# A scan and feed-forward layer on eight cores: earlier x loads, a one-instruction residual and a shorter tree top

### What is the reference?

```python
def attn(x, W_m, v_vec, W_proj, out_scale):      # x here is layernorm(x)
    xn = x * rsqrt(mean(x * x) + EPS_RMS)
    M = (xn @ W_m.T).reshape(B, T, k, 2, 2)      # T = 2048, k = 256
    M = M / max(frobenius_norm(M), 1e-6)
    S = prefix products over T: S[t] = M[t] @ M[t-1] @ ... @ M[0]
    h = (S @ v_vec).reshape(B, T, 2 * k)
    return x + out_scale * (h @ W_proj.T)

def ffn(x, W1, W2, W3, bias):                    # x here is layernorm(x)
    return tanh(x @ W1 @ W2 @ W3 + bias)

x = x + attn(layernorm(x))
x = x + ffn(layernorm(x))
```

### What was edited?

All of the first eight x tiles are asked for at the start, three of them into the memory of the tree's nodes (`xe`); tiles 8 to 12 follow as the first five are normalised. GpSimd asks for the projection weights (wpx, scaleb) right after the scan weights, and for w1t as soon as the bias rows are made, no longer after the fold; VectorE folds them before the first sum of squares. The residual, until now scaled and shifted by ScalarE and then added by VectorE, becomes one VectorE instruction, and its shift goes into the last addition. The variances' small VectorE instructions move into ScalarE's activations. The tree stops at level 7, whose four steps are applied one after the other, and `between` now also fills levels 2 and 3. The tanh results get four buffers instead of one, and the last additions of chunks 0 and 1 move behind and into other work.

```diff
--- before.py
+++ after.py
@@ -143,10 +146,17 @@
             off, n = 1024 - (2048 >> (lv - 1)), 2048 >> lv
             return states[:, off:off + n].rearrange("p (c n) -> p c n", c=2)
 
+        def x1(j):
+            if j < XR:
+                return xr[:, j, :]
+            if j < 8:
+                return xe[:, j - XR, :]
+            return xr[:, (j - 8) % XR, :]
+
         def sem(name):
...
         def wait_full(e, q):
@@ -191,8 +199,8 @@
 
         def sync_program(e):
             def load_x(j):
-                e.dma_start(out=xr[:, j % XR, :],
-                            in_=x_d[128 * j:128 * (j + 1), :]).then_inc(x_in[j % XR], 16)
+                e.dma_start(out=x1(j),
+                            in_=x_d[128 * j:128 * (j + 1), :]).then_inc(x_in[j], 16)
 
             def load_x2(c):
                 for k in range(4):
@@ -213,11 +221,11 @@
                     e.dma_start(out=y_d[128 * j:128 * (j + 1), :],
                                 in_=x2[c][:, k, :]).then_inc(y_out, 16)
 
-            for j in range(XR):
+            for j in range(8):
                 load_x(j)
-            for j in range(NT - XR):
-                e.wait_ge(xn_ready, j + 1)
-                load_x(j + XR)
+            for j in range(8, NT):
+                e.wait_ge(xn_ready, j - 7 if j < 8 + XR else j - XR + 1)
+                load_x(j)
             wait_full(e, pair("w23", 0, 7))
             load_x2(0)
             e.wait_ge(xn_ready, NT)
...
@@ -243,12 +251,11 @@
             for ei in range(4):
                 e.dma_start(out=weh[:, 2 * ei:2 * ei + 2, :, :],
                             in_=ws_d[:, 2 * ei:2 * ei + 2, :, :]).then_inc(wm_in[ei], 16)
+            e.dma_start(out=wpx, in_=wp_d).then_inc(wp_in, 16)
+            e.dma_start(out=scaleb, in_=sb_d).then_inc(wp_in, 16)
             e.dma_start(out=w3, in_=w3_d).then_inc(w3_in, 16)
             e.dma_start(out=w2t, in_=w2_d).then_inc(w2_in, 16)
             e.wait_ge(bias_rows, 3)
-            e.dma_start(out=wpx, in_=wp_d).then_inc(wp_in, 16)
-            e.dma_start(out=scaleb, in_=sb_d).then_inc(wp_in, 16)
-            e.wait_ge(folded, 4)
             e.dma_start(out=w1t, in_=w1_d).then_inc(w1_in, 16)
 
         def tensor_program(e):
...
@@ -435,13 +435,13 @@
                         OP.mult)
                 mul.then_inc(dve_step, 1)
                 multiplied = next(own_steps)
-                if between and lv >= 4:
-                    between(2 * (lv - 4))
+                if between and lv >= 2:
+                    between(2 * (lv - 2))
                 e.wait_ge(dve_step, multiplied)
                 e.tensor_tensor(dst, dst, tmp, OP.add).then_inc(dve_step, 1)
                 added = next(own_steps)
-                if between and lv >= 4:
-                    between(2 * (lv - 4) + 1)
+                if between and lv >= 2:
+                    between(2 * (lv - 2) + 1)
                 e.wait_ge(dve_step, added)
...
             def up_sweep(c, between):
-                for lv in range(1, 10):
+                if c == 0:
+                    e.wait_ge(xn_ready, 8)
+                for lv in range(1, TOP + 1):
                     combine(lv, c, between)
 
             def down_sweep(c, between):
                 if c == 0:
                     e.wait_ge(v_in, 16)
-                top = state(9)
-                wait_own(e.tensor_copy(top, carry))
-                wait_own(products(node_tmp(9),
-                                  node(9, c).rearrange("p (i k) u -> p i k u", i=2),
-                                  top, 2))
-                wait_own(row_sums(carry, node_tmp(9)))
-                for lv in range(9, 1, -1):
+                top = state(TOP).rearrange("p i (h u) -> p i h u", h=2)
+                mats = node(TOP, c).rearrange("p (i k) (h u) -> p i k h u", i=2, h=2)
+                tmp = node_tmp(TOP)[:, :, 0:2]
+                last = (512 >> TOP) - 1
+                wait_own(e.tensor_copy(top[:, :, :, 0], carry))
+                for u in range(last + 1):
+                    wait_own(e.tensor_tensor(
+                        tmp.rearrange("p (i k) h -> p i k h", i=2), mats[:, :, :, :, u],
+                        top[:, :, :, u].unsqueeze(1).broadcast_to([128, 2, 2, 2]),
+                        OP.mult))
+                    wait_own(row_sums(top[:, :, :, u + 1] if u < last else carry, tmp))
+                for lv in range(TOP, 1, -1):
                     st = state(lv)
                     children = state(lv - 1).rearrange("p i (u two) -> p i u two", two=2)
                     products(node(lv, c), evens(lv - 1, c), st,
                              1024 >> lv).then_inc(dve_step, 1)
                     multiplied = next(own_steps)
                     e.tensor_copy(children[:, :, :, 0], st)
-                    if between and lv >= 4:
-                        between(2 * (9 - lv))
+                    if between and lv >= 2:
+                        between(2 * (TOP - lv))
                     e.wait_ge(dve_step, multiplied)
                     row_sums(children[:, :, :, 1], node(lv, c)).then_inc(dve_step, 1)
                     added = next(own_steps)
-                    if between and lv >= 4:
-                        between(2 * (9 - lv) + 1)
+                    if between and lv >= 2:
+                        between(2 * (TOP - lv) + 1)
                     e.wait_ge(dve_step, added)
                 st = state(1)
...
             def add_projection(c, k):
-                q = pair("proj", c, k)
-                e.wait_ge(resid, 4 * c + k + 1)
+                q, j = pair("proj", c, k), 4 * c + k
+                x2_halves = x2[c][:, k, :].rearrange("p (f n) -> p f n", f=2)
+                e.wait_ge(x2_in[j], 16)
                 wait_full(e, q)
-                e.tensor_tensor(x2[c][:, k, :].rearrange("p (f n) -> p f n", f=2),
-                                x2[c][:, k, :].rearrange("p (f n) -> p f n", f=2),
-                                ps[q % 4][:, :, :], OP.add).then_inc(pair_free[q % 4], 1)
+                e.scalar_tensor_tensor(
+                    x2_halves, x2_halves, sr[:, j:j + 1], ps[q % 4][:, :, :],
+                    OP.mult, OP.add).then_inc(pair_free[q % 4], 1)
...
-            def variances_2(lo, hi):
-                e.tensor_scalar(var2[:, lo:hi], mv2[:, lo:hi, 1], EPS_LN, None,
-                                OP.add).then_inc(moments2, hi - lo)
-
-            def shifts_2(lo, hi):
-                e.wait_ge(roots2, hi)
-                e.scalar_tensor_tensor(b2[:, lo:hi], mv2[:, lo:hi, 0], -1.0, r2[:, lo:hi],
-                                       OP.mult, OP.mult).then_inc(shifts2, hi - lo)
+                    wait_own(e.bn_aggr(mv2[:, j, :], bn6[:, k, :]))
+
+            def means_2(lo, hi):
+                e.tensor_scalar(negm[:, lo:hi], mv2[:, lo:hi, 0], -1.0, None,
+                                OP.mult).then_inc(means2, hi - lo)
...
+            def between_additions_and_moments(c):
+                def step(n):
+                    if n < 4:
+                        add_projection(c, n)
+                    else:
+                        moments_2(c, (n - 4) // 2, (n - 4) % 2)
+                        if n % 2 == 1:
+                            moments_2(c, (n - 4) // 2, 2)
+                return step
...
             def finish(c, k):
+                j = 4 * c + k
                 wait_evac(e, pair("ffn", c, k))
-                e.tensor_tensor(x2[c][:, k, :], x2[c][:, k, :], th[:, k, :],
-                                OP.add).then_inc(y_ready, 1)
-
+                e.scalar_tensor_tensor(x2[c][:, k, :], x2[c][:, k, :], b1[:, 0, j:j + 1],
+                                       th[c][:, k, :], OP.add, OP.add).then_inc(y_ready, 1)
+
+            def between_outputs(n):
+                if n >= 8:
+                    finish(0, n - 8)
+
+            e.memset(eps[:, 0:1], EPS_LN).then_inc(consts, 1)
+            e.memset(eps[:, 1:2], EPS_LN * EPS_RMS).then_inc(consts, 1)
+            e.memset(ones[:, :], 1.0).then_inc(consts, 1)
+            wait_own(e.memset(rows[:, :], 0.0))
             for j in range(4):
                 for part in range(3):
                     moments_1(j, part)
-                variances_1(j, j + 1)
                 shifts_1(j, j + 1)
+            for j in range(4, 6):
+                for part in range(3):
+                    moments_1(j, part)
+            shifts_1(4, 6)
             split_bias()
-            for lo in (4, 6):
-                for j in range(lo, lo + 2):
-                    for part in range(3):
-                        moments_1(j, part)
-                variances_1(lo, lo + 2)
-                shifts_1(lo, lo + 2)
+            for j in range(6, 8):
+                for part in range(3):
+                    moments_1(j, part)
+            shifts_1(6, 8)
+            fold()
...
             sum_squares(0)
             normalise(0)
             up_sweep(0, between_moments_1(8))
-            variances_1(8, 12)
```

(120 more changed lines are left out.)

5 lines of the change are left out of this document (4 added, 1 removed).

### What did one profiled run look like?

The page is one execution under the profiler, slowest core; times in us unless marked ns, Lnnn a source line. Parts: engine busy times, 40 slices in busy tenths (PEclk is TensorE's granted clock), DMA queues, the critical chain, the costliest instruction groups (busy, mean ns, idle before and its releaser), DMA issues.

```text
span 330.4 us, 3609 instructions; the slowest of 8 cores (327.1 to 330.4 us)
## 1 busy us (share of the span) xinstructions
PE 234.8 (71%) x1056; PEld 104.3 (32%) x1056; DVE 237.8 (72%) x440; ACT 153.7 (47%) x172; POOL 5.1 (2%) x13
## 2 busy tenths in 40 slices
PE   0127860259994799708299699498986993799993
PEld 0013420114442444303034344143432441244431
DVE  1348210259989704999898999898999978996772
ACT  0651810564525921039615959016596019324481
POOL 4001000000000000000000000000000000000000
PEclk9999995559999599967879899789997998599999
DMA  5999998960000899200160004630714006852387
GB/s 148 219 231 219 185 190 201 346 222 0 2 0 1 172 163 270 96 0 0 10 248 0 2 0 95 162 126 0 254 36 94 0 0 244 140 225 63 64 275 267
DMA packets 25523, 41.03 MB, mean 124 GB/s; under 512 B 18112, under 2 KB 18112, under 8 KB 24992
## 3 DMA queue, kind: packets, MB, share of 16 engines
q1 hardware_dynamic: 23808, 29.37, 29.5%
q0 software_dynamic: 1296, 11.01, 17.7%
q10 hardware_dynamic: 400, 0.43, 0.5%
HBM read 36.60 MB, written 8.39 MB: 136 GB/s over the span
## 4 chain that ended last, share of the span: by engine, by line
DVE 50%; DMA 20%; issue 12%; ACT 7%; PE 7%; DVEq 1%; ACTq 1%; SPq 0%
DMA xr<-x 19%; DVE nodes L431 13%; DVE nodes L441 7%; DVE abcd L420 5%; PE ps L318 5%; DVE nodes L448 5%; DVE bn L519 3%; DVE sq L412 3%; ACT xn L633 2%; DVE bn L517 2%; DVE x L510 2%; DVE sq L414 1%; DVE bn L385 1%; DMA xnT<-xn 1%; DVE x L562 1%
## 5 line engine op out<-in xcount | busy, mean ns | idle before, releaser
L277 PE MATMUL ps<-xnT,weh 128*128 128x512 bf16 x256 | 62.8, 410 | 8.7 <-ACT xnT L640 8.7
L318 PE MATMUL ps<-w,xnT 128*128 128x512 bf16 x256 | 60.6, 392 | 1.5 <-DMA xnT<-xn 1.5
L261 PE MATMUL ps<-ident_sb,xn 128*128 128x128 bf16 x128 | 13.1, 269 | 46.5 <-ACT xn L633 45.1
L301 PE MATMUL ps<-wpb,hxy 128*128 128x512 bf16 x128 | 32.6, 417 | 14.9 <-ACT abcd L655 10.4
L383 DVE BATCH_NORM_STATS2 bn<-xr 128x6 f32<-128x512 f32 x16 | 11.1, 692 | 43.0 <-DMA xr<-x 42.8
L277 PEld LDWEIGHTS ps<-xnT,weh 128*128 128x128 bf16 x256 | 26.3, 104 | 43.7 <-issue 18.4
L288 PE MATMUL ps<-w,w1t 128*128 128x512 bf16 x128 | 32.6, 422 | 10.6 <-DVE x L510 10.6
L668 ACT ACTIVATE w<-ps 128x1024 bf16<-128x1024 f32 x16 | 16.4, 1023 | 47.3 <-PE ps L288 47.3
L318 PEld LDWEIGHTS ps<-w,xnT 128*128 128x128 bf16 x256 | 25.5, 100 | 34.7 <-issue 6.2
L288 PE MATMUL ps<-w,w2t 128*128 128x512 bf16 x128 | 28.9, 388 | 0.0
L431 DVE TENSOR_TENSOR nodes<-nodes 128x1024 f32<-128x1024 f32 (+7 forms) x64 | 24.4, 420 | 3.3 <-DVE bn L385 0.3
(11 more groups left out here) (61 smaller groups left out, 245.8 us busy)
## 6 DMA issues: line engine op xcount, KB each, us to landing
xr<-x SPq DMA_DIRECT2D x16, 512.0 KB, 18.8
x<-x SPq DMA_DIRECT2D x16, 512.0 KB, 7.3
y<-x SPq DMA_DIRECT2D x16, 512.0 KB, 3.5
weh<-w_scan POOLq DMA_DIRECT2D x4, 512.0 KB, 20.5
w<-w POOLq DMA_DIRECT2D x1, 2048.0 KB, 39.9
w2t<-w_t POOLq DMA_DIRECT2D x1, 2048.0 KB, 54.2
wpx<-w_proj POOLq DMA_DIRECT2D x1, 2048.0 KB, 33.3
w1t<-w_t POOLq DMA_DIRECT2D x1, 2048.0 KB, 19.8
```

Source lines behind the costliest of these rows:

```text
L261: mm = e.matmul(ps[q % 4][:, g // 4, 128 * (g % 4):128 * (g % 4 + 1)], xn[:, k, 128 * g:128 * (g + 1)], ident[:, :], start=(g % 4 == 0), s ...
L277: mm = e.matmul(ps[q % 4][:, h, :], weh[:, 2 * ei + h, g, :], xnT[c % 2][:, g, :], start=(g == 0), stop=(g == 7))
L301: mm = e.matmul(ps[q % 4][:, f, :], hxy[:, i, 128 * k:128 * (k + 1)], wpb[:, i, 512 * f:512 * (f + 1)], start=(i == 0), stop=(i == 3))
L318: mm = e.matmul(ps[q % 4][:, f, :], xnT[c % 2][:, g, 128 * k:128 * (k + 1)], w123[:, g, 512 * f:512 * (f + 1)], start=False, stop=(g == 7))
```

### What were the times without the change?

| measure | value |
|---|---|
| median of 3 runs | 333.73 us |
| the profiled execution | 331.95 us |
| its span (slowest core) | 330.4 us |
| busy PE / DVE / ACT | 234.8 / 237.8 / 153.7 us |
| DVE's share of the chain that ended last | 50% |
| DMA's share of it | 20%, of which the x tiles 19% |
| x tiles (xr), 512 KB each, issue to landing | 18.8 us, median of 16 |
| w2t, 2,048 KB, issue to landing | 54.2 us |
| w1t, 2,048 KB, issue to landing | 19.8 us |

### Faster or slower?

Run time went down by 4.2%.

The changed kernel takes 319.89 us, the median of 3 runs (318.66 to 320.05). Its ratio to the kernel before is 0.9576, 95% interval 0.953 to 0.9621: 13.8 us faster, where 28 us were forecast. 319.89 us lies 0.1 us inside the upper end of the stated range, and the slowest of the three runs outside it, so that the range held is luck. The profiled execution took 320.05 us and its span is 318.5 us, 11.9 us shorter than the 330.4 us before.

The account below looks back on a forecast made before the run. VectorE, which carries the scan, was taken to bound the kernel. Gains of 13, 4.6, 11.7 and about 2 us sum to 31.3 us; 333.7 - 31.3 + 4 gives about 306 us, 80% between 297 and 320 us.

Parts of the forecast that it names:

- First stage, 13 us: VectorE's wait for the eighth x tile: queued some 20 us earlier, two thirds counted, 13 us gained.
- The fold, 4.6 us: Fold of the projection weights before the first down sweep moves into the wait for the first squares: 4.6 us gained.
- The wait beside w1t, 11.7 us: Second stage: w1t asked for long before the late tiles; of VectorE's 13.70 us idle 2 stay, 11.7 us gained.
- New waits for tiles 9 to 12, 4 us against: Tiles 9 to 12 needed earlier while w3, w2t and w1t, pushed back, still load: 4 us off the gain.
- The tree top, 2 us over four chunks: Tree top loses two of eleven dependent steps, each 0.27 us apart: about 2 us gained over four chunks.
- the one-instruction residual: Residual leaves ScalarE, which is not what ends there, and costs VectorE nothing new.
- I leave the tail at nothing: Kernel end: output additions entering the last loop cost about what the freed tanh buffers give back; nothing counted.
- The rival, that the additions merely lengthen the last loop: Last VectorE loop, a follow-up's rival: moving four additions out saves only 5.1 us, to 314 or 315 us; no chance given.
- The way to the other side, 336 us by starving x tiles: First up sweep: early weights starve x tiles, VectorE stands 20 us, last loop adds 2 us, 336 us; slower 0.05.

### Why was the prediction right about the way and the front, and wrong about the end?

The main cause of the outcome has two halves. The weights' new order, with the earlier fold, gained 22.9 us: with the projection weights behind w3 and w2t again, the fold before the first down sweep and w1t behind the fold, the kernel took 342.79 us instead of 319.89 us. And 15 us of the gain were given back because SyncE issues in order: transposes of the third and fourth chunk stood behind stores that wait for output additions, which the change had made later. With both sets of transposes moved ahead of these stores the kernel took 304.23 us, 15.7 us less: the last output addition came 20.7 us earlier, and twelve stores left for the end instead of eight took 5.5 us of that back (8.7 instead of 3.2 us behind that addition).

- **Size and way.** Faster was right. 306 us were forecast and 319.89 us measured: 13.8 us gained instead of 28. That this lies inside the stated range of 297 to 320 us, by 0.1 us, is luck. The sum of the forecast, all of it for the front, was 31.3 us less 4 us for new waits, 27.3 us. VectorE's fourth division by the norms stood at 238.61 us before and at 211.40 us after, 27.2 us earlier. That the two agree so closely is luck as well: the first stage gave 2.6 us more than its term, the wait beside w1t 1.2 us less, and the new wait took 2.1 us more.

- **First stage, 13 us: about the right size, wrong reason.** The forecast said that the eighth x tile comes sooner because it is asked for 20 us sooner, of which two thirds would count. It was asked for 16 us sooner (by 4.8 instead of at 21.01 us). The first sum of squares did move from 66.92 to 51.30 us, 15.6 us. But with tiles 6 to 8 asked for as late as before, the eighth landed by 42.9 us instead of 42.7 us and the kernel took 318.77 us: the early request gave nothing, and that 13 us came near the 15.6 us is luck. The x queue had a backlog in any case, and what runs beside it sets its pace. With the order of the weights put back and all eight tiles still asked for first, the eighth tile kept VectorE waiting until 58.80 us and the first sum of squares stood at 66.89 us. The windows of 10 us say why (the last number of a line is GB/s). First the kernel before, in which w3 and w2t run from 30 to 50 us and the projection weights with their scale from 60 to 69 us:

```profile
30.00:40.00 10.00, 8.72 (x44) 3.90 (x43) 4.80 (x13) 5.41 (x7) 1.07 (x2) 1.00 1.04 195
40.00:50.00 10.00, 6.86 (x32) 2.92 (x30) 1.50 (x3) 2.85 (x4) 0.00 (x0) 1.00 1.00 181
...
60.00:70.00 10.00, 2.33 (x17) 1.69 (x18) 3.73 (x8) 8.26 (x10) 0.00 (x0) 0.50 0.95 335
```

  then the kernel after, in which the projection weights land near 37 us (3.76 + 33.6) and w3 and w2t follow:

```profile
30.00:40.00 10.00, 8.45 (x49) 4.03 (x48) 5.81 (x11) 6.86 (x10) 0.00 (x0) 1.00 1.03 313
40.00:50.00 10.00, 6.90 (x43) 3.29 (x41) 8.61 (x15) 6.26 (x9) 0.53 (x1) 1.00 1.01 186
```

  The DMA engines are fully busy in all of these, but move 313 to 335 GB/s beside the float32 projection weights and 181 to 195 GB/s beside w3 and w2t, which change from float32 to bfloat16 on the way. The sixth to eighth tiles, asked for from 3.7 to 4.8 us, land 27.8, 33.7 and 37.9 us later, through this fast stretch.
  The rates count bytes as they arrive: the page has 11.01 MB in GpSimd's queue, which is the sum of the weights' sizes on arrival. The page also has 36.60 MB read from HBM, while the sizes of all loads on arrival add up to 28.2 MB; the difference, 8.4 MB, is the size of the converted weights once more, so these are read at twice the size at which they arrive. In the kernel before, VectorE read the seventh tile at 43.94 us and got the eighth only at 58.78 us:

```profile
58.78 0.69 DVE L383 BATCH_NORM_STATS2 bn<-xr 128x6 f32<-128x512 f32 x1 [13.24 <-DMA xr<-x]
```

  A tile of 0.52 MB in 14.8 us is 35 GB/s. That leaves 146 to 160 GB/s of the 181 to 195 for the converted weights; counted as read, twice that and the 35 GB/s make an estimated 327 to 355 GB/s, no less than the 313 to 335 beside the float32 weights. By this estimate the engines read at much the same pace in both stretches, and the order decides whether 8.4 MB of w3 and w2t, as read, or 2.6 MB of projection weights and their scale pass beside the last of the eight tiles. No run separated the conversion from the layout of those weights.

- **The fold, 4.6 us: right.** The forecast had the fold leave its place before the first down sweep and fall into a wait. The gap between the second sum of squares and that sweep held the fold's 4.62 us before; the lead grew from 11.5 us (100.82 against 89.28 us) to 16.1 us (109.04 against 92.96 us) across it.

- **The wait beside w1t, 11.7 us: right in kind.** The forecast had w1t asked for long before the late tiles, which would then meet no weight load. The 13.70 us wait became short ones of 1.64 and 1.57 us, so 10.5 us went. With w1t alone asked for again in the middle of the late tiles, a wait of 12.84 us came back and the kernel took 328.19 us. These 8.3 us are net of the wait that early w1t causes.

- **New waits for tiles 9 to 12, 4 us against: 6.07 us.** The forecast had these tiles needed earlier, while weights still load. VectorE waited 6.07 us in the first up sweep, until 84.99 us. w1t, asked for at 42.25 us with 42.4 us to land, had just landed at 84.7 us: the tile came when the weight queue was empty. With w1t asked for late this wait was gone.

- **The tree top, 2 us over four chunks: more in the first, less behind it.** The forecast took two of eleven dependent steps of 0.27 us off each chunk. With the order of the weights put back the first sum of squares stood where it stood before, and the second came at 98.71 instead of 100.82 us, so the shorter up sweep, the moments now placed in its long levels and the variances' small instructions that left it gave 2.1 us there together. From the third division by the norms to the fourth VectorE took 48.50 us before (190.11 to 238.61) and 48.28 us after (163.12 to 211.40): 0.2 us a chunk rather than 0.5. The forecast had the one-instruction residual cost VectorE nothing new; it takes 1.28 us a tile where the addition took 1.22 us, which takes back 0.24 us of a chunk's gain.

- **The step that failed: "I leave the tail at nothing".** The forecast set the output additions that enter the last loop against what the freed tanh buffers give back. That counts the time of the additions and of the tanh, and leaves out who waits for the additions' results. The store of a tile waits for its addition, and in SyncE's list the next chunk's transposes come after those stores. The additions of chunk 0 had moved into the last down sweep and those of chunk 1 into the last loop, so the transposes of chunks 2 and 3 moved with them: their tiles were ready at 247.1 and 279.7 us, their first transposes issued at 257.14 and 291.02 us, 10.1 and 11.3 us later, where the kernel before had 3.5 and 0.1 us. TensorE stood 17.42 and 8.71 us before the products that need them; over the whole span its idle time before such products grew from 1.5 to 26.1 us. With the additions of chunk 1 alone put back before the last loop the kernel took 307.15 us, 12.7 us less; with the last transposes alone ahead of the stores of chunk 1 it took 314.17 us, because the twelve stores then left had to be written at the end: 9.2 us passed behind the last addition, and 3.0 to 3.2 us in the two kernels with eight left. The rival, that the additions merely lengthen the last loop, can hold for at most some 3.4 of the 12.7 us. Against the kernel before, the loop is no longer at all: its four additions of the projection start within 13.36 us before (295.73 to 309.09 us) and 13.18 us after (272.80 to 285.98 us).

- **The way to the other side, 336 us by starving x tiles: not seen.** The forecast allowed for x tiles that starve beside the early weights, with VectorE standing 20 us in the first up sweep. x tiles did come late in the up sweep, for 6.07 us and not for 20.

How the losses at the end divide between the order, the stores written last and the clock after each pause stays open in the single microseconds: the runs change more than one of them at once.

### What carries over to other kernels?

When an operation is moved later, follow its result through every engine's list: a store that waits for it holds back everything issued behind it on that engine, here transposes on the critical path. Before a load is asked for earlier, see whether its queue is backlogged; if it is, as here, look instead at the order and the size, as read, of what shares the DMA engines. And stores moved out of the way must still be written: leave them a stretch before the end in which the DMA engines are idle.

### What did the runs show of the hardware?

- A busy DMA share of 1.00 stood for 181 GB/s beside the weights that are converted on the way, and one of 0.95 for 335 GB/s beside those that are not. The rate counts bytes as they arrive, and the converted weights are read at twice that size; counted as read, the estimate above gives 327 to 355 GB/s beside them. Neither the busy share nor the rate on arrival tells alone how much is read.
- After its pause of 8.71 us TensorE took 6.34 us for sixteen products, and 3.62 us for as many in the groups that followed. The windows show the granted clock at 0.51 of full speed there, close to the 1.2 GHz level, and at 0.97 from 300 us on: about 2.7 us lost behind the pause.

```profile
290.00:300.00 10.00, 5.21 (x13) 1.89 (x14) 5.33 (x5) 4.70 (x5) 0.00 (x0) 0.51 0.91 240
300.00:318.00 18.00, 12.80 (x59) 5.50 (x57) 5.14 (x4) 4.09 (x4) 0.00 (x0) 0.97 0.48 188
```
